# Another order of the same pieces in a four-layer kernel

## The edit

All five texts of `ORDER_TEXT` are put in another order, and TensorE pieces get other banks. `S.low` (and `qkv` on ScalarE) come first in the scan instead of late in it; the loads `weight.0` and `raw.0` come ahead of `rows`; `weight.1` to `weight.3` come among the loads of the scan. In sequence 0 `prod.4` goes from GpSimd to VectorE; in sequence 1 `prod.3` and `prod.5` go from VectorE to GpSimd; `0.A.low.2` goes from GpSimd to VectorE. A few pieces of `high`, `low`, `kx`, `high2`, `low2` and `hidden` of the later stages also move between engines. In stage P `xproj` and `dtproj` come ahead of `bcproj` and `b_turn`. No operation is added, removed or changed.

```diff
 ORDER_TEXT = {
     "pe": """
-        0.P.bcproj@2 0.P.b_turn@1 0.P.xproj@2 0.P.dtproj@0 1.P.bcproj@2 0.S.spread.0 1.P.xproj@3
-        0.S.spread.1 1.P.dtproj@2 1.P.b_turn@3 0.S.spread.3 0.S.sum.0@0 0.S.spread.4 0.S.sum.1 0.S.sum.2
-        0.S.spread.6 0.S.scales.0@2 0.S.sum.3 0.S.spread.7 0.S.sum.4 1.S.spread.0 0.S.sum.5 0.S.sum.6
-        0.S.scales.1@2 1.S.spread.2 0.S.scales.2@1 0.S.sum.7 1.S.sum.0@2 1.S.spread.4 0.A.turn.0@3 1.S.sum.1
-        0.A.ffn.0.0@0 0.A.ffn.0.1@3 0.A.ffn.0.2@1 1.S.spread.6 0.A.ffn.0.3@0 0.A.ffn.0.4@3 0.A.ffn.0.5@1
-        1.S.sum.2 1.S.sum.3 0.A.ffn.0.6@0 0.A.ffn.0.7@1 1.S.sum.4 1.S.sum.5 0.A.down.0.0.0@1 0.A.down.0.0.1
...
+        0.P.xproj@2 0.P.dtproj@1 0.P.bcproj@2 0.P.b_turn@0 0.S.spread.0 1.P.xproj@3 1.P.bcproj@1
+        0.S.spread.1 0.S.spread.3 1.P.dtproj@2 0.S.scales.0@0 0.S.sum.0@1 0.S.spread.4 0.S.sum.1 0.S.sum.2
+        0.S.spread.6 1.P.b_turn@0 0.S.scales.1@3 0.S.sum.3 0.S.spread.7 0.S.sum.4 1.S.spread.0 0.S.sum.5
+        0.S.sum.6 1.S.spread.2 0.S.sum.7 1.S.spread.4 1.S.sum.0@3 0.S.scales.2@2 0.A.turn.0@0 1.S.sum.1
+        0.A.ffn.0.0@1 0.A.ffn.0.1@0 1.S.spread.6 0.A.ffn.0.2@2 1.S.sum.2 1.S.sum.3 0.A.ffn.0.3@1
+        0.A.ffn.0.4@0 0.A.ffn.0.5@2 0.A.ffn.0.6@1 0.A.ffn.0.7@0 1.S.sum.4 0.A.down.0.0.0@4 0.A.down.0.0.1
...
     "act": """
-        0.P.bcproj 0.P.xproj 0.P.abs 0.P.exp 0.P.ln 0.P.b_turn 0.P.decay 0.S.dA.0 0.S.dA.1 1.P.bcproj
-        1.P.xproj 0.S.dA.2 0.S.dA.3 1.P.b_turn 1.P.abs 1.P.exp 0.S.dA.4 1.P.ln 0.S.dA.5 0.S.dA.6 0.S.dA.7
-        0.S.dA.8 0.S.dA.9 0.S.sizes.0 0.S.dA.10 0.S.dA.11 0.S.dA.12 1.P.relu 0.S.dA.13 0.S.sizes.1 0.S.dA.14
-        0.S.dA.15 0.S.ternary.0 1.S.dA.0 1.S.dA.1 1.S.dA.2 1.S.dA.3 0.S.sizes.2 1.S.dA.4 1.S.dA.5 1.S.dA.6
-        0.S.ternary.1 1.S.dA.7 0.A.turn.0 1.S.dA.8 0.A.ffn.0.0 1.S.dA.9 0.A.ffn.0.1 0.S.qkv 1.S.dA.10
-        0.A.ffn.0.2 0.A.high.0 0.A.ffn.0.3 1.S.dA.11 0.A.ffn.0.4 1.S.dA.12 0.A.ffn.0.5 0.A.high.1
...
+        0.P.decay 0.P.xproj 0.P.abs 0.P.exp 0.P.bcproj 0.P.ln 0.P.b_turn 0.S.qkv 0.S.dA.0 0.S.dA.1 0.S.dA.2
+        0.S.sizes.0 1.P.bcproj 0.S.dA.3 0.S.dA.4 1.P.xproj 0.S.dA.5 0.S.dA.6 0.S.dA.7 1.P.abs 1.P.relu
+        0.S.dA.8 0.S.dA.9 1.P.exp 0.S.sizes.1 0.S.dA.10 0.S.dA.11 1.P.ln 0.S.dA.12 1.P.b_turn 0.S.dA.13
+        0.S.dA.14 0.S.ternary.0 0.S.dA.15 1.S.dA.0 1.S.dA.1 1.S.dA.2 1.S.dA.3 0.S.sizes.2 1.S.dA.4 1.S.dA.5
+        0.S.ternary.1 1.S.dA.6 1.S.dA.7 0.A.turn.0 1.S.dA.8 0.A.ffn.0.0 1.S.dA.9 0.A.ffn.0.1 1.S.dA.10
+        1.S.dA.11 0.S.ternary.2 0.A.ffn.0.2 0.A.ffn.0.3 0.A.high.0 1.S.dA.12 0.A.ffn.0.4 1.S.dA.13
...
     "dve": """
-        0.P.relu 0.S.delta 0.S.dbu.0 0.S.state.0 0.S.dbu.1 0.S.state.1 0.S.state.2 0.S.state.3 0.S.dbu.3
-        0.S.state.4 0.S.state.5 0.S.state.6 0.S.dbu.4 0.S.state.7 0.S.state.8 0.S.state.9 0.S.state.10
-        0.S.state.11 0.S.dbu.6 0.S.state.12 0.S.scales.0 0.S.dbu.7 0.S.state.13 0.S.state.14 1.S.dbu.0
-        0.S.state.15 1.S.state.0 1.S.state.1 1.S.state.2 1.S.state.3 1.S.dbu.2 0.S.scales.1 0.A.norm.0
-        0.A.aggr.0 1.S.state.4 0.A.eps.0 1.S.state.5 0.A.apply.0 1.S.state.6 0.S.scales.2 0.A.turn.0
-        1.S.dbu.4 1.S.state.7 0.A.ffn.0.0 0.A.gate.0.0 0.A.ffn.0.1 0.A.gate.0.1 1.S.prod.3 0.A.ffn.0.2
-        1.S.state.8 0.A.gate.0.2 0.A.ffn.0.3 1.S.state.9 0.A.gate.0.3 0.A.ffn.0.4 1.S.state.10 0.A.ffn.0.5
...
+        0.P.relu 0.S.delta 0.S.dbu.0 0.S.state.0 0.S.dbu.1 0.S.state.1 0.S.state.2 0.S.state.3 0.S.state.4
+        0.S.dbu.3 0.S.state.5 0.S.state.6 0.S.state.7 0.S.dbu.4 0.S.scales.0 0.S.state.8 0.S.state.9
+        0.S.state.10 0.S.dbu.6 0.S.state.11 0.S.prod.4 0.S.dbu.7 0.S.state.12 0.S.state.13 0.S.state.14
+        1.S.dbu.0 0.S.state.15 1.S.state.0 1.S.state.1 0.S.scales.1 1.S.state.2 1.S.dbu.2 1.S.state.3
+        0.A.norm.0 0.A.aggr.0 1.S.state.4 0.A.eps.0 1.S.state.5 0.A.apply.0 0.S.scales.2 1.S.state.6
+        0.A.turn.0 1.S.dbu.4 1.S.state.7 1.S.state.8 1.S.state.9 1.S.state.10 0.A.ffn.0.0 0.A.ffn.0.1
+        0.A.gate.0.0 1.S.dbu.6 0.A.gate.0.1 1.S.state.11 0.A.ffn.0.2 0.A.ffn.0.3 0.A.gate.0.2 0.A.gate.0.3
+        1.S.state.12 0.A.ffn.0.4 0.A.ffn.0.5 0.A.gate.0.4 0.A.gate.0.5 1.S.state.13 0.A.ffn.0.6 0.A.ffn.0.7
...
     "pool": """
-        0.S.dbu.2 0.S.prod.0 0.S.prod.1 0.S.prod.2 0.S.dbu.5 0.S.prod.3 0.S.prod.4 1.S.delta 0.S.prod.5
+        0.S.low 0.S.dbu.2 0.S.prod.0 0.S.prod.1 0.S.prod.2 0.S.dbu.5 0.S.prod.3 1.S.delta 0.S.prod.5
         0.S.prod.6 1.S.dbu.1 0.S.prod.7 1.S.prod.0 1.S.dbu.3 0.A.norm.0 1.S.prod.1 1.S.prod.2 1.S.dbu.5
-        0.S.low 0.A.low.0 1.S.prod.4 0.A.low.1 1.S.dbu.7 0.A.low.2 1.S.prod.6 1.S.prod.7 0.A.norm.1
-        1.A.norm.0 0.B.kx.0 0.B.kx.1 1.A.low.0 1.A.low.1 0.B.kx.2 1.A.low.2 1.A.norm.1 1.B.kx.0 1.B.kx.2
-        1.S.low2.1 1.B.kx.3 0.B.norm.2 0.C.hidden.0 0.C.hidden.1 0.C.low.0 0.C.low.1 1.B.norm.2 0.C.low.2
-        0.C.norm.3.0 0.C.norm.3.1 1.C.norm.3.0 1.C.norm.3.1
+        1.S.prod.3 1.S.prod.4 1.S.dbu.7 0.A.low.0 0.A.low.1 1.S.prod.5 1.S.prod.6 1.S.prod.7 0.A.norm.1
+        1.A.norm.0 0.B.kx.0 0.B.kx.1 1.A.low.0 1.A.low.1 0.B.kx.2 0.B.kx.3 1.A.norm.1 1.S.low2.0 1.S.low2.1
+        1.B.kx.0 1.B.kx.1 0.B.norm.2 1.S.low2.2 0.C.hidden.0 1.B.norm.2 1.C.low.2 0.C.norm.3.0 0.C.norm.3.1
+        1.C.norm.3.0 1.C.norm.3.1
     """,
     "sp": """
-        0.P.rows 0.S.B.2 0.S.C.0 0.S.C.1 0.S.raw.0 0.S.C.2 0.S.C.3 0.S.B.5 0.S.C.4 1.P.rows 0.S.raw.1
-        0.S.C.5 1.S.B.1 1.S.B.3 0.S.C.6 0.S.C.7 0.S.raw.2 1.S.C.0 1.S.C.1 0.S.weight.0 1.S.C.2 1.S.B.5
-        1.S.C.3 1.S.C.4 1.S.C.5 1.S.C.6 1.S.B.7 1.S.C.7 0.S.weight.1 0.S.weight.2 0.S.weight.3 0.S.weight.4
+        0.S.weight.0 0.S.raw.0 0.P.rows 0.S.B.2 0.S.C.0 0.S.C.1 0.S.C.2 0.S.weight.1 0.S.raw.1 1.P.rows
+        0.S.B.5 0.S.C.3 0.S.C.4 0.S.weight.2 0.S.C.5 1.S.B.1 1.S.B.3 0.S.C.6 0.S.C.7 0.S.weight.3 0.S.raw.2
+        1.S.C.0 1.S.C.1 1.S.C.2 1.S.C.3 1.S.B.5 1.S.C.4 1.S.C.5 1.S.C.6 1.S.B.7 1.S.C.7 0.S.weight.4
         0.C.store.0 0.C.store.1 1.C.store.0 1.C.store.1
     """,
 }
```

More of the change, by code:

```diff
@@ L52 @@
-        1.S.sum.2 1.S.sum.3 0.A.ffn.0.6@0 0.A.ffn.0.7@1 1.S.sum.4 1.S.sum.5 0.A.down.0.0.0@1 0.A.down.0.0.1
-        0.A.down.0.0.2 0.A.down.0.0.3 0.A.down.0.1.0@0 0.A.down.0.1.1 0.A.down.0.1.2 0.A.down.0.1.3
-        1.S.sum.6 1.S.sum.7 0.B.turn.1@1 0.B.k@6 1.A.turn.0@0 0.B.q@4 0.B.v@1 1.A.ffn.0.0@2 1.A.ffn.0.1@3
-        1.A.ffn.0.2@1 1.A.ffn.0.3@6 1.A.ffn.0.4@5 1.A.ffn.0.5@0 0.B.score.0.0@2 0.B.score.0.1@7
-        0.B.score.0.2@1 1.A.ffn.0.6@4 0.B.score.1.0@3 1.A.ffn.0.7@5 0.B.score.1.1@2 0.B.score.1.2@0
@@ L57 @@
[L57 to L71, removed]
@@ L72 @@
-        1.C.down.1.1.0@6 1.C.down.1.1.1 1.C.down.1.1.2 1.C.down.1.1.3
+        0.P.xproj@2 0.P.dtproj@1 0.P.bcproj@2 0.P.b_turn@0 0.S.spread.0 1.P.xproj@3 1.P.bcproj@1
[3 more added lines that the diff above has]
+        0.A.ffn.0.0@1 0.A.ffn.0.1@0 1.S.spread.6 0.A.ffn.0.2@2 1.S.sum.2 1.S.sum.3 0.A.ffn.0.3@1
@@ new lines @@
+        0.A.ffn.0.4@0 0.A.ffn.0.5@2 0.A.ffn.0.6@1 0.A.ffn.0.7@0 1.S.sum.4 0.A.down.0.0.0@4 0.A.down.0.0.1
+        0.A.down.0.0.2 0.A.down.0.0.3 0.A.down.0.1.0@0 0.A.down.0.1.1 0.A.down.0.1.2 0.A.down.0.1.3
+        1.S.sum.5 1.S.sum.6 1.S.sum.7 0.B.turn.1@5 0.B.k@0 0.B.q@1 1.A.turn.0@6 0.B.v@5 1.A.ffn.0.0@7
+        1.A.ffn.0.1@4 1.A.ffn.0.2@6 1.A.ffn.0.3@3 1.A.ffn.0.4@1 0.B.score.0.0@4 1.A.ffn.0.5@2 1.A.ffn.0.6@6
+        0.B.score.0.1@5 1.A.ffn.0.7@0 1.A.down.0.0.0@7 0.B.score.0.2@1 0.B.score.1.0@3 0.B.score.1.1@6
@@ new lines @@
+        0.B.score.1.2@0 1.A.down.0.0.1 1.A.down.0.0.2 1.A.down.0.0.3 1.A.down.0.1.0@1 1.A.down.0.1.1
+        1.A.down.0.1.2 1.A.down.0.1.3 0.B.ptrans.0.0@5 0.B.score.2.0@6 0.B.ptrans.0.1@2 0.B.ptrans.0.2@5
+        0.B.ptrans.1.0@4 0.B.score.2.1@0 0.B.score.2.2@1 0.B.ptrans.1.1@3 1.B.turn.1@7 0.B.ptrans.1.2@5
+        0.B.score.3.0@4 0.B.score.3.1@6 0.B.score.3.2@2 0.B.ptrans.2.0@5 1.B.k@0 1.B.q@1 0.B.pv.0@3
+        0.B.ptrans.2.1@7 0.B.ptrans.2.2@0 1.B.v@4 0.B.ptrans.3.0@6 0.B.rd.0@5 0.B.ptrans.3.1@2
@@ new lines @@
+        0.B.ptrans.3.2@1 1.B.score.0.0@5 1.B.score.0.1@0 1.B.score.0.2@1 0.B.rd.1@6 0.B.pv.1@7
+        1.B.score.1.0@2 1.B.score.1.1@3 1.B.score.1.2@5 0.B.out_proj@0 1.B.ptrans.0.0@2 1.B.score.2.0@6
+        1.B.ptrans.0.1@0 1.B.ptrans.0.2@3 1.B.score.2.1@2 1.B.score.2.2@4 1.B.ptrans.1.0@5 1.B.ptrans.1.1@1
+        1.B.ptrans.1.2@7 1.B.score.3.0@6 1.B.score.3.1@3 1.B.score.3.2@0 0.C.turn.2@5 1.B.ptrans.2.0@7
+        1.B.pv.0@2 0.C.ffn.1.0@4 1.B.ptrans.2.1@1 1.B.rd.0@6 1.B.ptrans.2.2@5 1.B.ptrans.3.0@7 0.C.ffn.1.1@0
@@ new lines @@
+        1.B.ptrans.3.1@5 1.B.ptrans.3.2@1 0.C.ffn.1.2@3 1.B.pv.1@7 1.B.rd.1@4 0.C.ffn.1.3@2 1.B.out_proj@0
+        0.C.ffn.1.4@5 0.C.ffn.1.5@7 0.C.ffn.1.6@6 0.C.ffn.1.7@2 1.C.turn.2@5 0.C.down.1.0.0@6 0.C.down.1.0.1
+        1.C.ffn.1.0@7 1.C.ffn.1.1@1 1.C.ffn.1.2@3 1.C.ffn.1.3@2 1.C.ffn.1.4@1 1.C.ffn.1.5@3 1.C.ffn.1.6@2
+        0.C.down.1.0.2 0.C.down.1.0.3 1.C.ffn.1.7@0 0.C.down.1.1.0@1 0.C.down.1.1.1 0.C.down.1.1.2
```

(26 more changed lines are left out.)

42 lines of the change are left out of this document (21 added, 21 removed).

## The program it belongs to

```python
x = layernorm(x + selective_scan_block(x))      # projections, softplus, 16 states, scan over 256 steps
x = layernorm(x + ternary_ffn(x))               # silu(x Wup') * (x Wgate') -> Wdown', W' ternary
x = layernorm(x + window_attention(x))          # 16 heads of 16, window 64
x = layernorm(x + ffn(x))                       # silu(x Wg) * (x Wu) -> Wd
# x: (16, 256, 256) float32; hidden size 1024 in both feed-forward layers

def _selective_scan(u, delta, A, B, C, D):
    dA = jnp.exp(delta[..., None] * A[None, None])
    dBu = (delta * u)[..., None] * B[:, :, None, :]
    # h = dA_t * h + dBu_t ;  y_t = sum_n h[n] * C_t[n]
    return y + u * D[None, None, :]
```

## The kernel as it stood

| | us |
|---|---|
| median of 3 timed runs, slowest core (lowest to highest) | 186.64 (186.47 to 187.06) |
| span of the profiled execution, slowest of 8 cores | 184.1 (cores: 181.0 to 184.1) |
| PE busy | 153.7 (83%) |
| DVE busy | 143.6 (78%) |
| ACT busy | 124.9 (68%) |
| POOL busy | 96.1 (52%) |

### One profiled run, no edit

One profiled execution on the slowest core, in us unless ns is written; L12 is line 12 of the kernel. 1 busy time (PEld: TensorE's weight loads), 2 busy tenths in 40 slices (PEclk: granted clock), 3 DMA queues, 4 the chain that ended last, 5 costly groups with the idle time before them and its releaser, 6 DMA issues.

```text
span 184.1 us, 3315 instructions; the slowest of 8 cores (181.0 to 184.1 us)
## 1 busy us (share of the span) xinstructions
PE 153.7 (83%) x1122; PEld 132.3 (72%) x1122; DVE 143.6 (78%) x276; ACT 124.9 (68%) x323; POOL 96.1 (52%) x73
## 2 busy tenths in 40 slices
PE   7775376856959598866999999999999999999990
...
DVE  0159999997798899978689889897896727478973
ACT  2179689996978889405889989999996642553100
POOL 7302999999899698971078400218910092200031
PEclk9999957655587969997999999999999999999999
DMA  5379959799523279800000000000000000000011
...
DMA packets 8672, 14.74 MB, mean 80 GB/s; under 512 B 784, under 2 KB 4560, under 8 KB 8656
## 3 DMA queue, kind: packets, MB, share of 16 engines
...
## 4 chain that ended last, share of the span: by engine, by line
PE 57%; POOL 19%; issue 9%; DVE 8%; ACT 5%; POOLq 1%; DVEq 0%; ACTq 0%
PE ps L1036 27%; POOL hs L495 10%; PE ps L1138 8%; PE ps L1185 6%; PE ps L1210 3%; PE ps L1172 3%; POOL th L495 3%; PE ps L1174 3%; PE ps L1173 3%; PE ps L1013 2%; ACT ps L742 2%; PE ps L1105 1%; POOL hs L486 1%; POOL rstd L688 1%; DVE hs L486 1%
## 5 line engine op out<-in xcount | busy, mean ns | idle before, releaser
L742 ACT ACTIVATE ps<-delta,A_neg 128x255 f32<-128x255 f32 x64 | 27.1, 462 | 3.8 <-DVE hs L873 3.0
L873 DVE TENSOR_TENSOR_SCAN hs<-ps,hs 128x512 f32<-128x512 f32 x24 | 28.3, 1208 | 1.3 <-POOL hs L486 1.3
L1066 PE MATMUL ps<-ident,hs 128*128 128x128 f32 x96 | 19.1, 364 | 8.0 <-POOL hs L495 7.7
L813 ACT ACTIVATE P<-ps,nb 128x128 f32<-128x128 f32 (+1 forms) x64 | 24.5, 411 | 1.2 <-DVE nb L976 1.0
L688 POOL TENSOR_TENSOR rstd<-var_eps,half_neg 128x2 f32<-128x2 f32 (+1 forms) x10 | 6.4, 636 | 33.0 <-DVE var_eps L896 32.7
L1066 PEld LDWEIGHTS ps<-ident,hs 128*128 128x128 f32 x96 | 15.8, 191 | 10.7 <-POOL hs L495 10.3
L538 POOL TENSOR_TENSOR Kx<-k_parts,head 128x1024 fp32r<-128x1024 f32 x6 | 11.4, 1895 | 19.6 <-DVE k_parts L948 15.0
L924 DVE SCALAR_TENSOR_TENSOR th<-th,ps 128x256 f32<-128x256 f32 x32 | 12.9, 414 | 9.1 <-ACT gate L771 7.6
L495 POOL TENSOR_TENSOR hs<-hs,cs 128x1024 f32<-128x1024 f32 x7 | 16.5, 2363 | 0.5 <-DVE hs L873 0.3
L976 DVE TENSOR_REDUCE nb<-ps 128x2 f32<-128x384 f32 (+1 forms) x24 | 13.9, 595 | 2.3 <-PE ps L1174 2.3
L486 POOL TENSOR_TENSOR hs<-du,bs 128x1024 f32<-128x1024 f32 x4 | 9.5, 2372 | 11.0 <-DVE hs L486 11.0
...
## 6 DMA issues: line engine op xcount, KB each, us to landing
...
```

The source lines that it names most:

```text
L742: last = act.activation(dA[g % len(dA)][:, h, 1:], delta[j][:, h, 1:], ACT.Exp, scale=A_neg[:, h, i:i + 1])
L813: last = act.activation(dst, bank(j, "B", kind, u, b)[:, n * wid:(n + 1) * wid], ACT.Exp, bias=nb[:, u % 2, q, h:h + 1], accum_out=den[:, ...
L873: dve.tensor_tensor_scan(flat, dA[(j * NS + i) % len(dA)].rearrange("p h t -> p (h t)"), flat, 0.0, ALU.mult, ALU.add).then_inc(scn.sem, 1)
L1066: last = nc.tensor.matmul(y[:, t * D + h * P:t * D + (h + 1) * P], hs_slots[(j * NP + n) % STATES][:, m, h, t * P:(t + 1) * P], ident[:], ...
```

## Measured

The edit cost 9.3% of the run time.

The changed kernel takes 203.75 us (median of 4 runs, 203.45 to 204.22) where the kernel before takes 186.56 us beside it: a ratio of 1.093, 95% interval 1.089 to 1.097, 17 us slower. All eight cores are slower (196.2 to 202.5 us in the profiled execution).

A forecast was written before the change was run, and what follows sets the result against it. TensorE bounds the second half; GpSimd's scan chain sets the hand-over to stage B. Of 2.8 us less GpSimd work about 1 us is left after the later start; with 0.5 us from the second half, 186.64 - 1.5 gives 185.1 us, range 181.5 to 189.

The forecast's parts named there:

- TensorE is busy without a gap from 90 to 175 us, so stages B and C can win back little, I count 0.5 us.: Second half, stages B and C: TensorE full at full granted clock, its work unchanged; other orders and banks win 0.5 us.
- VectorE loses two products of 1.22 us and gains one and a low part, about 0.5 us less.: First half, on VectorE: the moved products and low part leave about 0.5 us less work.
- the 3.90 us at which I booked the low part of the attention weights on GpSimd: First half, GpSimd: this 3.90 us split leaves the chain after its start and runs ahead of the first scan input.
- GpSimd's chain has net 2.8 us less work.: First half, GpSimd after its 17.48 us start: two low parts and one product leave, two products come; net 2.8 us less.
- GpSimd's first scan input starts 1 to 2.5 us later.: Start of GpSimd's scan: late row store behind 1.75 MB of weights and the split first delay it 1 to 2.5 us.
- wrong reasons: Start of GpSimd's scan: row store coming after the softplus input, and GpSimd's 3.90 us split done first.
- the strongest way to the other side: Loads: weights ahead of and among B and C loads start GpSimd 5 us late or cause repeated waits; 189 us.

## Looking back

### Why the prediction was wrong

I forecast 185.1 us, slightly faster than the 186.6 us before, with a 31% chance of slower; the kernel took 203.75 us, far outside my range of 181.5 to 189 us.

**The main cause is two effects of the new order that no count of work shows.** First, VectorE is held up by GpSimd: 16.2 us of its busy time are instructions stretched beside a GpSimd instruction, 1.0 us before. Cutting the three weight splits that GpSimd makes in the second half to 2 of 2048 columns took the changed kernel from 203.75 to 198.0 us and left the old one as it was; and one such split moved from VectorE to GpSimd in the old kernel, and nothing else, took that kernel from 186.24 to 191.69 us. Second, the rows that the scan reads come late behind weights: with the new load order in the old kernel, and nothing else, it went from 186.53 to 194.41 us. In the changed kernel this second effect is read from the trace only, as no run took it away by itself. With the old first half ahead of the new second half the kernel took 196.45 us, so the second half costs 10.2 us by itself, which leaves 7 us to the first.

**TensorE is busy without a gap from 90 to 175 us, so stages B and C can win back little, I count 0.5 us.** This step failed worst. TensorE was nearly full there (96% or more of every 10 us from 90 to 170 us, at the full clock), which told what could be won, and I took it for what could be lost as well. The sum has no term for the two weight splits of 2.29 us that go from VectorE to GpSimd in this half, where they take 4.5 to 4.6 us each. In the changed kernel TensorE stands idle for 3.44 us at 121.7 us, waiting for two small VectorE instructions that take 4.93 us instead of 0.73 us beside a GpSimd weight split. Behind the idle stretch the granted clock is down, as the busy time by engine over windows of 5 us shows (the changed kernel; the clock is the third number from the end, 0.50 is 1.2 GHz):

```profile
120.00:125.00 5.00, 1.65 (x12) 1.08 (x10) 4.89 (x3) 2.24 (x10) 4.56 (x2) 0.90 0.00 0
125.00:130.00 5.00, 4.91 (x17) 3.69 (x18) 3.85 (x7) 3.50 (x15) 0.00 (x0) 0.50 0.00 0
```

When the three weight splits were cut to 2 columns the changed kernel went to 198.0 us and the old one stayed (ratio 1.0005): 5.7 of the 10.2 us go with these three. From the traces it is the collisions and not GpSimd's queue, as GpSimd stood idle behind the first two splits until VectorE was ready. TensorE had the same 796 matmuls from the hand-over to the last norm: it was idle there for 4.2 us before, 10.3 us in the changed kernel and 6.0 us with the splits cut, and busy for 94.7, 98.9 and 96.0 us. Moving the first of the three back to VectorE gained nothing by itself (203.56 us): the norm was fast again, but VectorE had 2.3 us more to do and met the next split. The other 4.5 us were not tried apart. The trace has 3.4 us more of hold-ups there (three low and high parts of sequence 1 beside GpSimd's `kx` and low parts, 2.6 us, for one of which TensorE waits 1.55 us, and one high part near the end, 0.8 us), and the order itself may have a share.

**VectorE loses two products of 1.22 us and gains one and a low part, about 0.5 us less.** The count was right for the first half and the price wrong. The low part costs 0.69 us alone; in the changed kernel the two low parts in a row take 3.94 us beside GpSimd's products, and TensorE waits 0.96 and 2.01 us for them in the down projection. GpSimd's last product then waits 2.88 us for VectorE's last scan. In these traces a piece has no fixed duration on VectorE: it depends on what GpSimd does at that moment. Even the 3.90 us at which I booked the low part of the attention weights on GpSimd were stretched: it took 3.44 us in the changed kernel. The Trainium skill, in "SBUF — State Buffer", section "Who interferes with whom", states the rule: the two engines share one pair of SBUF ports as an exclusive lock, taken by VectorE's copies, casts and `tensor_scalar` in their 2-port modes, and, against a GpSimd instruction that reads SBUF, by instructions with two SBUF inputs; the one that comes second waits for the whole instruction of the first. The traces agree: stretched are `tensor_scalar` (two in 4.93 us instead of 0.73 us), the SBUF copy (3.10 us instead of 0.29 us), the cast (1.02 us instead of 0.42 us) and the low part with two SBUF inputs, while the scans with one input in PSUM keep 1.21 us beside GpSimd's products all along.

**GpSimd's chain has net 2.8 us less work.** Right as a count, and the trace bears it out: from its first scan input to the end of its last product but one the chain took 62.2 us instead of 60.9 us, although 4.4 us of waits for rows are in it. But the late start (3.2 us) and these waits outweigh it, and that product ended 4.4 us later (82.83 instead of 78.41 us). The chain was short of rows: it waited 7.8 us for loads that it did not wait for before.

**GpSimd's first scan input starts 1 to 2.5 us later.** It started 3.2 us later (20.67 instead of 17.48 us), so this term was too small, and I gave wrong reasons a share. The late row store costs nothing beyond the loads in the old kernel (with the new load order 194.85 us with it, 194.41 us without), and the split of the attention weights ahead of it was done at 17.3 us, 3.36 us before the rows were there. I had no term at all for the later waits, 2.15 and 2.24 us for rows, though I named them as the strongest way to the other side, at 189 us. With the load order alone the old kernel took 194.4 us, 7.9 us more, where I had priced this way at 2.4 us. There the store of 32 KB, issued at 6.8 us, let its readers go 8.2 us later instead of 1.5 us; in the changed kernel it is issued at 11.84 us and they go at 14.63 us. The Trainium skill says in "DMA: Bandwidth & Descriptors", section "Queues, rings and completion order", that each DMA engine takes the descriptors of a ring in order, and that all loads issued by SyncE share one row of rings. From this it follows that a small transfer behind big ones waits for them, and the 8.2 us agree with that.

**What stays open.** The new load order was tried in the old kernel. In the changed kernel other pieces were moved to suit it (the sums over the raw weights come earlier on ScalarE), and with the old load order put back there ScalarE stood still for 10.79 us and the kernel took 211.07 us. So the 7.9 us are not its price in the changed kernel: the first norm of sequence 0 came 9.3 us late in the old kernel with the new loads and 5.8 us late in the changed one. How the 8 us ahead of the hand-over divide between waits for rows (7.8 us on GpSimd) and the 2.5 us of held-up low parts is read from the trace and not shown by a run. What the products that changed engines cost there was not tried either.
